# A linear-attention stage with head-wise products and the key sums as stationary operand of the normaliser

## The edit

- Normaliser: the 16-column matrix of key sums is now stationary and the queries move (128 columns); the four products of a unit write four different groups of 16 output rows, at rows 0, 32, 64, 96, and are accumulated over the eight chunks.
- z is inverted with heads on the partitions (no split, no turning), copied into a float32 matrix `wide` with four groups of rows, and spread by one float32 product a unit instead of one bf16 product.
- Values times keys: per head one product of 64 stationary and 64 moving columns, into one bank; two heads write the upper and the lower 64 rows. The mixed matrix is formed per head too.
- The copy of the values moves from ScalarE to VectorE. The bias is added in VectorE's last copy.
- The units are staggered anew (normaliser of u-3, spread of u-12, projection of u-13), and the first two key projections of batch 1 are put into the end of batch 0's query stage.

```diff
-                def accumulate(t):
-                    g = b * TPB + t
-                    pe.wait_ge(S["key_done"], 2 * (g + 1))
-                    pe.wait_ge(S["val_done"], 2 * (g + 1))
-                    if t == 0 and b > 0:
-                        pe.wait_ge(S["y_kept"], 2 * b)
-                    for c in range(8):
-                        last = nc.tensor.matmul(acc[:, c // 4, c % 4 * P:(c % 4 + 1) * P], val[:, g % 2, c * P:(c + 1) * P],
-                                                key[:, g % 2, c * P:(c + 1) * P], start=(t == 0 and c % 4 == 0),
-                                                stop=(t == TPB - 1), skip_group_check=True)
-                    last.then_inc(S["tile_used"], 1)
...
+            def accumulate(g):
+                pe.wait_ge(key_done, 2 * (g + 1))
+                pe.wait_ge(val_done, 2 * (g + 1))
+                if g == TPB:
+                    pe.wait_ge(z_kept, 1)
                 for c in range(8):
-                    last = nc.tensor.matmul(acc[:, 2, c:c + 1], keytotal[:, c * P:(c + 1) * P], m.ones[:, 0:1],
+                    for h in range(2):
+                        at = slice(c * P + DH * h, c * P + DH * (h + 1))
+                        last = nc.tensor.matmul(outer[DH * h:DH * (h + 1), 0, c * DH:(c + 1) * DH], val[:, g % 2, at],
+                                                key[:, g % 2, at], start=(g % TPB == 0 and c == 0),
+                                                stop=(g % TPB == TPB - 1), skip_group_check=True)
+                last.then_inc(tile_used, 1)
+
...
-                                     stop=True).then_inc(S["q_psum"], 1)
-
-                def norm_sum(u):
-                    half, c = u // 8, u % 8
-                    pe.wait_ge(S["q_done"], 16 * b + u + 1)
-                    if u == 0:
-                        pe.wait_ge(S["ksum2_done"], b + 1)
-                    for j in range(4):
-                        at = 16 * j + 2 * c
-                        last = nc.tensor.matmul(acc[:, 1 + half, at:at + 2], qry[:, half, c, j * P:(j + 1) * P],
-                                                ksum2[:, c, :], start=True, stop=True)
-                    last.then_inc(S["z_psum"], 1)
...
-                def spread(u):
-                    half, c = u // 8, u % 8
-                    if c == 0:
-                        pe.wait_ge(S["zt_kept"], 2 * b + half + 1)
-                    if u >= 2:
-                        pe.wait_ge(S["qz_done"], 16 * b + u - 1)
-                    nc.tensor.matmul(proj[:, 2 + u % 2, :], select[:, 2 * c:2 * c + 2, :].rearrange("p h d -> p (h d)"),
-                                     zT[:, half, :], start=True, stop=True).then_inc(S["spread_done"], 1)
-
...
+            def mixes(b, part):
+                if part == 0:
+                    pe.wait_ge(kvT_done, b + 1)
+                    if b > 0:
+                        pe.wait_ge(z_kept, 2 * b)
+                if 2 * b + part > 0:
+                    pe.wait_ge(mix_done, 2 * b + part)
+                for c in range(4 * part, 4 * part + 4):
+                    for h in range(2):
+                        rows = slice(DH * h, DH * (h + 1))
+                        last = nc.tensor.matmul(small[rows, 0, c % 4 * P:(c % 4 + 1) * P], kvT[rows, c * DH:(c + 1) * DH],
+                                                w["Wo"][rows, c * P:(c + 1) * P], start=True, stop=True,
                                                 skip_group_check=True)
-                    last.then_inc(S["qz_used"], 1)
-                    if c == 7:
-                        for j in range(4):
-                            last = nc.tensor.matmul(acc[:, half, j * P:(j + 1) * P], m.ones[0:1, :], w["bo"],
...
+            def normaliser(b, u):
+                half, c = u // 8, u % 8
+                pe.wait_ge(q_done, STEPS * b + u + 1)
+                if u == 0:
+                    pe.wait_ge(ksum_done, 2 * b + 2)
+                if u == 8:
+                    pe.wait_ge(mix_done, 2 * b + 2)
+                for j in range(4):
+                    last = nc.tensor.matmul((outer, small)[half][32 * j:32 * j + 16, 0, 0:P],
+                                            ksumcols[:, 16 * c:16 * (c + 1)], qry[:, u, j * P:(j + 1) * P],
+                                            start=(c == 0), stop=(c == 7), skip_group_check=True)
+                last.then_inc(z_psum, 1)
+
+            def spread(b, u):
+                half, c = u // 8, u % 8
+                if c == 0:
+                    pe.wait_ge(wide_done, 4 * (2 * b + half + 1))
+                if u == 0:
+                    pe.wait_ge(select_done, 1)
+                    pe.wait_ge(relu_done, 2 * TPB * (b + 1))
+                elif u == 1:
+                    pe.wait_ge(val_done, 2 * TPB * (b + 1))
+                else:
+                    pe.wait_ge(qz_done, STEPS * b + u - 1)
+                nc.tensor.matmul(proj[:, 2 + u % 2, :], select[:, 2 * c:2 * c + 2, :].rearrange("p h d -> p (h d)"),
+                                 wide[:, half, :], start=True, stop=True).then_inc(spread_done, 1)
+
+            def project_out(b, u):
+                half, c = u // 8, u % 8
+                pe.wait_ge(qz_done, STEPS * b + u + 1)
+                if u == 0:
+                    pe.wait_ge(mix_done, 2 * b + 2)
+                    if b == 0:
+                        pe.wait_ge(bias_done, 1)
+                if c == 0 and b > 0:
+                    pe.wait_ge(y_kept, 2 * (b - 1) + half + 1)
+                if c == 0 and half == 1:
+                    pe.wait_ge(ksum_done, 2 * b + 2)
+                for j in range(4):
+                    last = nc.tensor.matmul(yacc[:, half, j * P:(j + 1) * P], qz[:, (STEPS * b + u) % 3, j * P:(j + 1) * P],
+                                            mix[:, c, :], start=(c == 0 and j == 0), stop=(c == 7),
+                                            skip_group_check=True)
+                last.then_inc(qz_used, 1)
+
+            nc.tensor.matmul(yacc[:, 0, 0:P], m.ones[0:1, :], w["bo"], start=True, stop=True).then_inc(bias_psum, 1)
...
-                    nc.scalar.activation(keyrelu[:, n % 2, :], proj[:, n % 2, :], ACT.Relu).then_inc(S["q_free"], 1)
-                    if u == 10:
-                        keep_z(0)
-                keep_z(1)
+                        if b == 0 or t > 0:
+                            project_kv(2 * g + half)
+                    if t >= 1:
+                        accumulate(g - 1)
+                for u in range(STEPS + 13):
+                    if u < STEPS:
+                        query(b, u)
+                    if u == 0:
+                        accumulate((b + 1) * TPB - 1)
+                    if u == 1:
+                        key_sums(b)
+                    if u in (2, 3):
+                        mixes(b, u - 2)
+                    if 3 <= u < STEPS + 3:
+                        normaliser(b, u - 3)
+                    if 12 <= u < STEPS + 12:
+                        spread(b, u - 12)
+                    if b + 1 < BATCH and u == STEPS + 3:
+                        project_kv(STEPS * (b + 1))
+                    if u >= 13:
+                        project_out(b, u - 13)
+                if b + 1 < BATCH:
+                    project_kv(STEPS * (b + 1) + 1)
+
...
         @block.gpsimd
         def _(pool):
-            nc.gpsimd.memset(select[:], 0.0).then_inc(S["sel_done"], 1)
-            for r in range(3):
-                pool.wait_ge(S["sel_done"], r + 1)
-                nc.gpsimd.affine_select(out=select[:], in_=select[:], compare_op=ALU.not_equal, fill=1.0, base=-16 * r,
-                                        pattern=[[-1, 16], [0, 64]], channel_multiplier=1).then_inc(S["sel_done"], 1)
-            for b in range(BATCH):
-                for t in range(TPB):
-                    g = b * TPB + t
-                    pool.wait_ge(S["key_done"], 2 * (g + 1))
-                    if t == 0:
-                        if b > 0:
-                            pool.wait_ge(S["ksum_psum"], b)
-                        nc.gpsimd.tensor_copy(keytotal[:], key[:, g % 2, :]).then_inc(S["total_done"], 1)
-                    else:
-                        pool.wait_ge(S["total_done"], g)
-                        nc.gpsimd.tensor_tensor(keytotal[:], keytotal[:], key[:, g % 2, :],
-                                                ALU.add).then_inc(S["total_done"], 1)
...
+            def keys_values(n):
+                g, half = n // 2, n % 2
+                at = slice(half * BANK, (half + 1) * BANK)
+                if g >= 2:
+                    dve.wait_ge(tile_used, g - 1)
+                    dve.wait_ge(total_done, g - 1)
+                dve.wait_ge(v_psum, n + 1)
+                nc.vector.tensor_copy(val[:, g % 2, at], proj[:, 2 * (n % 2) + 1, :]).then_inc(val_done, 1)
+                dve.wait_ge(relu_done, n + 1)
+                nc.vector.scalar_tensor_tensor(out=key[:, g % 2, at], in0=featexp[:, n % 2, :], scalar=1.0,
```

(196 more changed lines are left out.)

143 lines of the change are left out of this document (13 added, 130 removed).

## The computation

```python
def _L0_attn_ref(x, Wq, Wk, Wv, Wo, bo):
    H, DH = (16, 64)
    EPS = 1e-06
    ...
    q = split_heads(x @ Wq)
    k = split_heads(x @ Wk)
    v = split_heads(x @ Wv)
    q = jax.nn.elu(q) + 1.0
    k = jax.nn.elu(k) + 1.0
    k_sum = k.sum(axis=2)
    z = jnp.einsum('bhnd,bhd->bhn', q, k_sum)[..., None] + EPS
    kv = jnp.einsum('bhnd,bhne->bhde', k, v)
    out = jnp.einsum('bhnd,bhde->bhne', q, kv) / z
    out = out.transpose(0, 2, 1, 3).reshape(x.shape[0], x.shape[1], H * DH)
    return out @ Wo + bo
```

## Where the time went without the edit

| | us |
|---|---|
| median of three runs | 3408.42 |
| profiled execution, own time | 3412.99 |
| span of its profile | 3411.2 |
| key-value stage of batch 0 / batch 1 (22 to 64 / 145 to 186 us) | 42 / 41 |
| query stage of batch 0 / batch 1 (64 to 145 / 186 to 264 us) | 81 / 78 |

### Its profile

The page is one execution under the profiler, slowest core; times in us unless marked ns, Lnnn a source line. Parts: engine busy times, 40 slices in busy tenths (PEclk is TensorE's granted clock), DMA queues, the critical chain, the costliest instruction groups (busy, mean ns, idle before and its releaser), DMA issues. The chain is left out here.

```text
span 3411.2 us, 56584 instructions
## 1 busy us (share of the span) xinstructions
PE 2975.7 (87%) x22176; PEld 1881.2 (55%) x22196; DVE 2095.6 (61%) x4291; ACT 1608.6 (47%) x3123; POOL 738.9 (22%) x580
## 2 busy tenths in 40 slices
PE   8997799998899989999999979879977888877698
PEld 6664355566666655666666746646643333333465
DVE  3338899935533355555455466555655898897545
ACT  5335588852422234444344355545646656643222
POOL 3102000000000000000000044333525667764100
PEclk9776699989899999999999989999999899899799
DMA  1000000001000010000000000000002333331000
GB/s 50 1 1 3 1 3 3 3 2 75 25 1 1 1 52 1 1 1 1 1 1 1 1 26 1 1 1 1 1 35 89 128 130 128 126 136 62 1 1 13
DMA packets 22585, 94.75 MB, mean 28 GB/s; under 512 B 2288, under 2 KB 4464, under 8 KB 21552
## 3 DMA queue, kind: packets, MB, share of 16 engines
q1 hardware_dynamic: 22320, 91.12, 7.6%
HBM read 89.80 MB, written 1.31 MB: 27 GB/s over the span
## 5 line engine op out<-in xcount | busy, mean ns | idle before, releaser
L221 POOL TENSOR_TENSOR norm_rstd<-norm_rstd,neghalf 128x4 f32<-128x4 f32 x60 | 61.1, 1018 | 1354.9 <-DVE norm_rstd L178 1354.9
L989 DVE TENSOR_REDUCE heads_halfmax<-heads_qmajor 128x1 f32<-128x512 f32 x512 | 316.4, 681 | 32.6 <-PE heads_qmajor L850 29.2
L3113 DVE TENSOR_TENSOR_SCAN stream_state<-stream_decay,stream_state 128x512 f32<-128x512 f32 x256 | 308.4, 1235 | 34.5 <-ACT stream_decay L2957 34.3
L954 ACT ACTIVATE weights<-heads_kmajor 128x1024 f32<-128x1024 f32 x256 | 259.2, 1026 | 71.6 <-PE heads_kmajor L862 65.8
L2799 PE MATMUL stream_yacc<-stream_state,ident 128*128 128x512 f32 x512 | 260.9, 639 | 0.0
L1761 DVE TENSOR_REDUCE many_negmax<-many_score 128x1 f32<-128x1024 f32 (+7 forms) x256 | 184.4, 751 | 100.8 <-PE many_score L1639 100.7
L1446 PE MATMUL swiglu_gate_up<-HT,weights 128*128 128x512 f32 x512 | 244.2, 600 | 0.0
L1723 ACT ACTIVATE many_probs<-many_score,many_negmax 128x1024 f32<-128x1024 f32 (+7 forms) x256 | 187.8, 738 | 101.0 <-DVE many_negmax L1761 97.3
L1712 ACT ACTIVATE many_probsT<-many_ring 128x512 f32<-128x512 f32 x192 | 107.6, 560 | 249.4 <-PE many_ring L1647 247.3
L2957 ACT ACTIVATE stream_decay<-weights,mamba_negA 128x512 f32<-128x512 f32 x256 | 171.1, 687 | 111.8 <-DVE stream_state L3113 109.1
L3075 POOL TENSOR_TENSOR stream_state<-XN,stream_state 128x1024 f32<-128x1024 f32 x85 | 200.3, 2357 | 105.7 <-DVE stream_state L3113 105.1
(11 more groups left out here) (495 smaller groups left out, 6228.9 us busy)
## 6 DMA issues: line engine op xcount, KB each, us to landing
XN<-mamba_crows SPq DMA_DIRECT2D x85, 512.0 KB, 3.7
stream_crow<-mamba_crows SPq DMA_DIRECT2D x43, 512.0 KB, 3.7
weights<-in_w_dram SPq DMA_DIRECT2D x1, 6148.0 KB, 17.5
weights<-in_w_dram SPq DMA_DIRECT2D x1, 4274.0 KB, 12.6
weights<-in_w_dram SPq DMA_DIRECT2D x1, 3296.0 KB, 10.5
weights<-in_w_dram SPq DMA_DIRECT2D x1, 2112.0 KB, 7.9
weights<-in_w_dram SPq DMA_DIRECT2D x1, 2102.0 KB, 7.8
weights<-in_w_dram SPq DMA_DIRECT2D x1, 2048.0 KB, 8.7
```

The source lines that it names most:

```text
L954: nc.scalar.activation(probs_of(k).rearrange("p (a n) -> p a n", a=2), kmajor[:, at:at + 2, :], ACT.Exp, scale=SC).then_inc(exp_done, 1)
L989: nc.vector.tensor_reduce(halfmax[:, g % 2, at, h % 2:h % 2 + 1], qmajor[:, (2 * n + j) % 3, :], AX, ALU.max).then_inc(max_done, 1)
L3113: nc.vector.tensor_tensor_scan(h[:, part(half)], decay[:, (2 * g + half) % DECAYS, :], h[:, part(half)], 0.0 if half == 0 else h[:, BANK - ...
```

## On the chip

The kernel now needs 1.8% less time.

The changed kernel takes 3350.06 us (median of four runs, 3349.73 to 3350.92) against 3409.33 us for four runs of the kernel before; the ratio is 0.9822, 95% interval 0.9805 to 0.9839. That is 59 us less, where 43 were forecast. The profiled execution took 3350.1 us, with a span of 3348.3 us; that of the kernel before took 3412.99 us, 3.7 us above its median.

The account below looks back on a forecast made before the run. TensorE was taken to bound the touched stages. 16 x (0.9 + 0.33 + 0.9 + 1.0) = 50 us, plus 4 and 4, gave 58 us in place of 81 and 78: 43 us saved, 3365 us, between 3350 and 3388.

Parts of the forecast that it names:

- the clock is where the time lies, and new products return it: Query stages, at mean clock 0.71 and 0.72: 43 us saved if steady, dense products hold the clock up.
- what made the clock fall: Query stages: two-column normaliser products alternating with query products halve the clock; a unit's normaliser goes from 0.95 to 1.71 us.
- stays about as it is: Key-value stage, 42 us: half the moving columns but twice the weight loads; VectorE has room for the value copy.
- the query stages: Both batches: 58 us each at full clock in place of 81 and 78, 43 us saved.
- four normaliser products of a unit: Query stage: groups run side by side, so a unit's four take about 0.33 us.
- spread: Query stage: becomes float32, from 0.39 us to about 0.9 a unit, like a query product.
- projection: Query stage: 1.0 us a unit at full clock, of 1.16 with overlap.
- a query product between normalisers: Query stage: a query product was put at 0.9 us a unit, of 1.10 that overlaps its neighbour.
- The waits on the inverse and a dip of the clock: Query stage: 4 us in the sum for two waits on the inverse and a short clock dip.
- The price of the float32 spread: Query stage: the spread in float32 goes from 0.39 us to about 0.9, counted against the gain.
- The way to the other side: Both query stages: sixteen columns leave the clock at half, 28 us more, about 3465 us; slower by over 0.3% had 0.04.

## Looking back

### Why the prediction gave the right direction and too small a gain

The forecast was 3365 us, 43 us less than before. The measured time, 3350.06 us, is 59 us less and lies at the very edge of the stated range of 3350 to 3388 us.

**Main cause.** The layer became 59 us shorter, 49.4 of them in the two query stages, where TensorE's granted clock went from a mean of 0.71 and 0.73 to 1.00. The stages of 82 and 81 us had 82 x 0.29 + 81 x 0.27 = 46 us to get back, as an estimate that lets everything in them, waits too, scale with the clock; the work itself, counted at full clock, hardly changed (58 and 59 us before, 57.0 and 56.1 us after). The other 9.2 us came from the key-value stages, at 1.00 in both kernels, where the products of values and keys became faster.

**Right: the clock is where the time lies, and new products return it.** The prediction took its whole gain from the query stages, on the condition that the new products hold the clock up, and they did. With the new products in the old order of the units the kernel took 3358.5 us (ratio 0.9841 to the kernel before, against 0.9822 for the whole change), so they bring most of the gain even where waits remain.

**Only partly right: what made the clock fall.** The prediction put it on the normaliser products with two moving columns, alternating with query products. They take part: given 128 moving columns in the otherwise unchanged kernel before, they left the clock at 1.00 in the stretch in which it had fallen to 0.50 for longest, and the kernel went from 3413 to 3388 us although it computed more. That is 25 us of 59, so they do not account for the whole. Nor are they sufficient: put back into the changed kernel they left the clock at 1.00 throughout the query stages, and cost 10 us of plain product time (3359.9 us).

The runs settle it for the long fall that begins at about 82 us in the kernel before, while only queries and normalisers run. Two-column products in the old order, with a wait of 0.22 us in about every second unit, fell to 0.50. Wider products in the same order, with the same waits, stayed at 1.00. The same two-column products in the new order, where these waits are gone, stayed at 1.00, both with all the old products (3377.2 us) and in the changed kernel (3359.9 us). So this fall took both the short products and the old order; whether it is the order itself or the waits that go with it, no run separates. Later, where the queries run out, two-column products together with the short bf16 spread fell to 0.50 with no wait in the records. In the changed kernel neither did alone: two-column products with the float32 spread (3359.9 us) and a bf16 spread with the new normaliser (3330.1 us) both stayed at 1.00. Why this is so stays open. The products alone gave 56 us against the 3414.8 us beside them, the order alone 38; they overlap, since both together give about 60.

**Wrong: the key-value stage "stays about as it is".** This is the step that failed, and the largest missing term: it stood in the sum with nothing and measured 9.2 us. The prediction set half the moving columns against twice the weight loads and called it even. A tile went from 5.22 to 4.71 us: the sixteen head-wise products take 1.08 us start to start, the eight full-width ones took 1.78, and some 0.2 us of the gain is lost at the change between the shapes. With the full-width products of values and keys put back into the changed kernel, the tile was 5.22 us again and the kernel took 3357.1 us, 7 us more. The weight loads did not double the time either: twice as many were busy for 16.2 us over the layer against 30.8 before. A full-width product takes 1.78 / 8 = 223 ns, so half its moving columns would be 111 ns if nothing overlapped; the head-wise ones take 67 ns each (1.08 us / 16). That is read here as the two heads of a pair, on the upper and the lower 64 rows, running partly side by side; no run puts narrow products on one half of the rows alone. The prediction had this reading at hand: it quoted a later layer's products into four groups of rows, 79 ns each, for the normaliser, and did not apply it to the pairs. The Trainium skill, "TensorEngine Tiling (Array Packing)", section "Key Properties", says that tiles can load weights and multiply in parallel and that a change of the tiling mode drains the engine. The trace is in line with both: 67 ns a product here, and 0.96 us in place of 0.86 for a 128x512 product that starts behind one of another shape.

**Mis-sized: the query stages.** The prediction took 81 + 78 us for them; its second window ended at 264 us, while the stage runs to 267.7 us, so the true sum is 162.6 us. After the change they take 113.1 us where it had 116. Singly the terms held: four normaliser products of a unit 0.34 us (forecast 0.33), spread 0.86 (0.9), projection 0.89 (1.0). But a query product between normalisers takes 1.06 us, not 0.9, and one with a normaliser on one side only 0.95, so each change of shape adds about 0.1 us. The waits on the inverse and a dip of the clock, 4 us in the sum, shrank to a wait of 0.95 us in each batch and no dip. Stage lengths and terms make 6.4 us of the missing 16, the key-value stage 9.2.

**The price of the float32 spread**, the product that copies the inverse over the rows of each head, was in the sum with 0.5 us a unit, 16 us over the 32 units. With a bf16 spread the changed kernel took 3330.1 us, so it is 20 us, and in that kernel nothing is bought with it on the clock's side.

**The way to the other side** (the products with sixteen stationary columns leave the clock at half, 3465 us) did not come: in the changed kernel all windows of the query stages are at 1.00, also those in which only such products and query products stand (68 to 76 us).

### What to carry to other kernels

Where a stage is bound by TensorE at a low granted clock, count its work at full clock first: here some 46 of 82 + 81 us were the clock's. Wider products alone gave 25 us of it back, although they had 64 times the columns, and a new order alone gave 38. A block-diagonal product is worth splitting by head when the two halves write separate halves of the output rows: here sixteen half products took 1.08 us and eight whole ones 1.78. Put a price on each change of shape, here about 0.1 us, and 0.2 us to and fro. Cut the stages by the first and last instruction, not by eye.

### What the runs showed of the hardware

The clock fell to half with TensorE busy in every window of its records (4.00 of 4 us, in the kernel before with the new order), so in this case the busy share in the records does not tell when it falls. Waits of 0.95 us in the changed kernel, and of 1.45 us in the one with the old order, left it at 1.00.

Times spread most in the two kernels with the longest falls: the eleven timed runs of the kernel before in the first two sets lie between 3405.05 and 3417.99 us, and the four with old products in new order between 3374.19 us (mean clock 0.936) and 3389.68 us (0.930). The changed kernel, at 0.939 to 0.940, stays within 1.2 us, though its two variants without dips in these query stages (two-column normaliser, bf16 spread) lay within 5.9 and 4.2 us.
